# Graph network megakernel: softmax groups of 5, 8 and 4 chunks with a new row layout, and a rebuilt setup

**Profiler page.** How to read it: one execution, slowest core, us unless ns; L and a number is a source line. 1 busy time by engine, 2 the same in 40 slices (tenths; PEclk the granted TensorE clock), 3 DMA queues, 4 the chain that set the end, 5 groups by cost and what they waited for, 6 DMA issues and landing times. The chain is left out here.

```text
span 4683.9 us, 90477 instructions
## 1 busy us (share of the span) xinstructions
PE 3991.2 (85%) x28626; PEld 3405.6 (73%) x28626; DVE 3500.0 (75%) x10718; ACT 2781.0 (59%) x6709; POOL 2592.2 (55%) x2460
## 2 busy tenths in 40 slices
PE   2699999999998998899699789858889778779997
PEld 1588888888896655577567556647779778679996
DVE  6688888888896444577477579957669758869997
ACT  0366666666675555477557659967734323347876
POOL 0577777777500000567277276527677377367774
PEclk8799999999999999999799799969999889889999
DMA  1555557777643333355334335533346434412221
GB/s 51 171 156 160 163 185 234 250 242 247 216 162 126 93 95 95 90 153 153 93 92 125 99 89 147 146 83 98 96 131 175 135 85 132 118 52 70 70 70 51
DMA packets 670976, 608.98 MB, mean 130 GB/s; under 512 B 76246, under 2 KB 531369, under 8 KB 669552
## 3 DMA queue, kind: packets, MB, share of 16 engines
q1 hardware_dynamic: 587392, 451.97, 30.7%
q0 software_dynamic: 83184, 152.34, 12.5%
HBM read 272.23 MB, written 334.57 MB: 130 GB/s over the span
## 5 line engine op out<-in xcount | busy, mean ns | idle before, releaser
L1060 POOL DMA_INDIRECT work<-table,grow x1176 | 1338.0, 1138 | 1443.6 <-SPq L355 979.8
L365 PE MATMUL bank<-ident,work 128*128 128x128 f32 x6664 | 992.3, 284 | 317.1 <-ACT work L1593 50.9
L365 PEld LDWEIGHTS bank<-ident,work 128*128 128x128 f32 x6664 | 780.1, 146 | 467.1 <-issue 146.5
L912 ACT ACTIVATE work<-bank 128x512 f32<-128x512 f32 x882 | 515.7, 596 | 314.3 <-PE bank L376 195.1
L376 PE MATMUL bank<-gS,work 128*128 128x128 f32 x3528 | 508.6, 290 | 28.8 <-ACT work L1490 23.3
L376 PEld LDWEIGHTS bank<-gS,work 128*128 128x128 f32 x3528 | 454.7, 201 | 49.3 <-ACT work L1490 32.8
L370 PEld LDWEIGHTS bank<-ident,work 128*128 128x128 f32 x2548 | 323.5, 152 | 183.2 <-issue 145.6
L795 POOL DMA_INDIRECT work<-in_x,work x392 | 383.3, 978 | 122.8 <-issue 112.7
L1071 DVE TENSOR_TENSOR_SCAN work<-same,work 128x512 f32<-128x512 uint8 x343 | 435.3, 1269 | 5.0 <-SPq L355 4.1
L1513 DVE TENSOR_TENSOR_SCAN work<-same,work,bank 128x512 f32<-128x512 uint8 x258 | 328.9, 1275 | 124.4 <-PE bank L370 85.4
L370 PE MATMUL bank<-ident,work 128*128 128x128 f32 x2548 | 374.3, 292 | 54.6 <-issue 34.4
(11 more groups left out here) (329 smaller groups left out, 8800.0 us busy)
## 6 DMA issues: line engine op xcount, KB each, us to landing
table<-work SPq DMA_DIRECT2D x931, 256.0 KB, 2.6
work<-table SPq DMA_DIRECT2D x245, 256.0 KB
work<-own SPq DMA_DIRECT2D x147, 256.0 KB, 2.9
work<-in_x SPq DMA_DIRECT2D x98, 256.0 KB, 3.3
out<-work SPq DMA_DIRECT2D x98, 256.0 KB
own<-work SPq DMA_DIRECT2D x98, 256.0 KB
work<-table,grow POOLq DMA_INDIRECT x1176, 3.1
work<-in_dst_all SPq DMA_DIRECT2D x8, 1568.5 KB, 6.3
```

The lines of the kernel that those rows point to most:

```text
L365: ins = nc.tensor.transpose(dst[:, j * P:(j + 1) * P], src[:, j * P:(j + 1) * P], ident[:, :])
L912: ins = nc.scalar.activation(d[buf][l], bank[l][:, :], ACT.Copy)
L1060: pool.indirect_dma_start(rows(into)[:, j, :], None, table[number][0:TAB + EP if layer == "heads" else TAB, :], bass.IndirectOffsetOnAxis( ...
```

**Starting point.**

| | before |
|---|---|
| median of 3 runs | 4682.37 us (4673.4 to 4698.16) |
| profiled execution | 4685.71 us, span 4683.9 us |
| TensorE matmul busy | 3991.2 us, 85% |
| TensorE weight load busy | 3405.6 us, 73% |
| VectorE busy | 3500.0 us, 75% |
| ScalarE busy | 2781.0 us, 59% |
| GpSimd busy | 2592.2 us, 55% |
| mean granted TensorE clock | 0.929 of full |
| DMA | 608.98 MB, mean 130 GB/s |

**Reference program.**

```python
def _L0_gnn_ref(z, edge_weight, src, dst, Wm, bm, W1, b1, W2, b2):
    msgs = z[dst] @ Wd + z[src] @ Ws + edge_weight[:, None] * ww + bm
    agg = where(deg > 0, segment_max(msgs, dst), 0)
    return relu(z @ W1a + agg @ W1b + b1) @ W2 + b2
def _L1_gnn_ref(x, ei, W_src, W_dst, att, bias):      # 3 layers, one head, self loops added
    for l in range(3):
        xs, xd = x @ W_src[l], x @ W_dst[l]
        e = leaky_relu(xs[src] + xd[dst], 0.2) @ att[l]
        a = exp(e - segment_max(e, dst)[dst])
        alpha = a / (segment_sum(a, dst)[dst] + 1e-16)
        x = relu(segment_sum(alpha[:, None] * xs[src], dst) + bias[l])
    return x
def _L2_gnn_ref(x, src, dst, weight, bias):           # mean over the incoming edges
    return concatenate([segment_sum(x[src], dst) * inv_deg, x]) @ weight.T + bias
def _L3_gnn_ref(x, ei, ...):                          # 3 GAT layers of 4 heads, self loops added
    # scores a_src[src] + a_dst[dst] by head, leaky relu, softmax over each destination's edges,
    # weighted sum; the last layer has 128 outputs by head and takes the mean of the heads
x = _layernorm(x + _L0(x)); x = _layernorm(x + _L1(x)); x = _layernorm(x + _L2(x)); x = _layernorm(x + _L3(x))
```

**Modification.** The groups of the softmax layers are no longer 7 chunks each: there are still seven, of 5, 8, 8, 8, 8, 8 and 4 chunks. A score row now lies at partition 32 x tile + 8 x head + place in the group, and each tile of 128 edges is scored by a matmul of 32 weight columns into its own quarter of the output (`tile_position`). All softmax layers use all 128 rows; the values at the ends of rows are brought into edge order by two more copies in each of the chain's steps m2 and s2. The buffers of the rings grow from 24 to 26, and all offsets in `ORDER` are new, with offsets of their own for the last chunks of a layer.

In setup the mask is no longer compared on all partitions: the compact comparison is written to DRAM as one byte an edge and read back onto 128 partitions by one DMA. The flags of the softmax are made in the first edge layer, with fewer steps, and the chain of the slot map and that of the weight products alternate on VectorE and TensorE.

```diff
-GC = 7
-GROUPS = [(q * GC, q * GC + GC) for q in range(NG)]
+def group_sizes():
+    ends = [5, 4]
+    middle = ECH - sum(ends)
+    n = -(-middle // 8)
+    return ends[:1] + [middle // n + (k < middle % n) for k in range(n)] + ends[1:]
...
-    "gat2_0": (66, 352,
+    "gat2_0": (64, 352,
...
+        "fequal:dve:700 fwide0:pe:760 fwide0:dve:820 fwide1:pe:880 fwide1:dve:940 fwide2:pe:1000 ..."
...
-            for n in range(SETUP_MASK):
-                if n >= 2:
-                    sp.wait_ge(s_mask, n - 1)
-                    settle(sp, s_sync)
-                sp.dma_start(mbuf[n % 2], a["dst_all"][n * MB:n * MB + MB + 1].partition_broadcast(P)).then_inc(s_mk[n % 2], 16)
+            sp.wait_ge(s_set, V_SET.index("cont") + 1)
+            settle(sp, s_sync)
+            sp.dma_start(compact(mask_row), compact_sb(cont8)).then_inc(s_mk, 16)
+            sp.wait_ge(s_mk, 16)
+            settle(sp, s_sync)
+            sp.dma_start(same[:, 0:EP], mask_row.partition_broadcast(P)).then_inc(s_mk, 16)
-        V_SET = ("clear ends q0b q0e q1b q1e tot rf0 rf1 rf2 rf3 rf4 rf5 fr turned lin").split()
-        P_SET = ("rrow q0r q0c q1r q1c tr rp0 rp1 rp2 rp3 rp4 rp5 fr turn lin").split()
+        V_SET = "clear lines heads cont ends q0b asd q0e gB q1b V3m q1e turned tot lin".split()
+        P_SET = "heads rrow q0r turn q0c q1r q1c lin tr".split()
...
-            def put_flags(n, nm):
-                reached(f"rf{n}")
-                pe_done(dve, f"rp{n}")
-                for g0 in range(0, NG, 3):
-                    g1 = min(g0 + 3, NG)
-                    link(v.tensor_copy(flag[nm][:, g0:g1, :],
-                                       bank[g0 // 3][:, 0:(g1 - g0) * GW].rearrange("p (g j) -> p g j", j=GW)))
-            for n in range(SETUP_MASK):
-                dve.wait_ge(s_mk[n % 2], (n // 2) * 16 + 16)
-                v.tensor_tensor(same[:, n * MB:(n + 1) * MB], mbuf[n % 2][:, 1:MB + 1],
-                                mbuf[n % 2][:, 0:MB], ALU.is_equal).then_inc(s_mask, 1)
...
+        def flags_vector(dve, name):
+            v = nc.vector
+            flat = [w.rearrange("p g j -> p (g j)") for w in (cc[:, :, :], wmark, wrun)]
+            if name == "equal":
+                link(dve, v.memset(wcc, 1.0))
+                v.tensor_tensor(wcc[:, :, 1:GW], own_dst[:, :, 1:GW], own_dst[:, :, 0:GW - 1], ALU.is_equal).then_inc(s_fv, 1)
+                return
+            dve.wait_ge(s_ft, F_PE.index(name) + 1)
...
             def row_ends(op):
-                v.tensor_tensor_scan(erow[:, 1:hp + 1], frow[:, g, 0:hp], x[0:1, 0:hp], 0.0, ALU.mult, op)
...
+                v.tensor_tensor_scan(lrow[:, 0:P], frow[:, g, :], x[0:1, 0:P], 0.0, ALU.mult, op)
...
+                v.tensor_copy(by_place(erow[:, 0:P]), by_line(lrow[:, 0:P]))
+                v.tensor_copy(by_place(erow[:, P:2 * P]), by_line(lrow[:, P:2 * P])).then_inc(CV, 1)
...
         def score(pe, layer, i, terms, to):
-            for t in range(TILES):
-                at = PADC - k0 - t
-                for n, (pad, of) in enumerate(terms):
-                    ins = nc.tensor.matmul(to[0:hp, 0:P], pad[:, at:at + hp], of[:, t * P:(t + 1) * P],
-                                           start=j0 == 0 and t == 0 and n == 0,
-                                           stop=j0 == GC - 1 and t == TILES - 1 and n == len(terms) - 1)
+            for n, (pad, of) in enumerate(terms):
+                for t in range(TILES):
+                    ins = nc.tensor.matmul(to[32 * t:32 * t + 32, 0:P], pad[:, PADC - place:PADC - place + 32], of[:, t * P:(t + 1) * P],
+                                           start=i == lo and n == 0, stop=i == hi - 1 and n == len(terms) - 1,
+                                           tile_position=(0, 32 * t))
```

**Outcome.** The edit saved 3.5% of the run time.

The changed kernel takes 4521.97 us (median of 4 runs, 4517.56 to 4524.8) against 4688.0 us for the kernel before on the same chip: a ratio of 0.9647, with a 95% interval of 0.9618 to 0.9677. The forecast was 4524 us.

A forecast was written before the change was run, and what follows sets the result against it. The prediction took a serial setup with no other engine working, and softmax layer ends where combining runs alone, as the bounds; 4682 - 88 (setup) + 12 (flags) - 82 (softmax) = 4524 us, range 4435 to 4610 us.

The forecast's parts named there:

- The setup: Serial setup before dense and map phases: flags (49.4 us) and mask (36.6 us) leave the path, ending near 62 us, 88 less.
- The flags in the first edge layer: First edge layer, VectorE and TensorE nearly full: the flags come back there in a shorter form, adding 12 us.
- The short first and last groups: Six softmax layers: last group of 4 saves 14 us, first group of 5 saves 3; 17 a layer, 102 us.
- the price of a chunk at the end: End of gat2_0: the seven last chunks take about 60 us, 8.6 us each.
- the move of the last chunks: Softmax layer ends: three chunks of combining move into the full part at perhaps 4 us each, saving 14 us a layer.
- the worth of the earlier start: Softmax layer starts: a first group of 5 starts the first chain some 10 us earlier, of which 3 count.
- The price of the layout: Softmax layers: 20 us taken off the gain for two added copies in m2 and s2 and the chain on 128 rows.
- new offsets as the way to lose time: Static orders fit worse: 0.6 us more wait per engine in 294 softmax chunks, 176 us, about 4780 us; slower by over 0.5%: 0.04.
- -88 + 12 - 82: Whole kernel: setup 88 us less, first-layer flags 12 more, softmax layers 82 less, from 4682 to 4524 us.
- The narrow scores: 4-head layers: narrower weight loads were left at zero gain.

**Why the total came out right, and most of its steps did not.**

The main cause of the 166 us is the setup, which is 87 us shorter. The other 79 us hang on the new offsets, the numbers that fix the order of work on each engine: with the old offsets put back into the changed kernel the first edge layer and the six softmax layers took 129 us more, and the new offsets of the first edge layer shortened it by 56 us in the kernel before. The groups of 5, 8 and 4 saved nothing that can be told.

**The setup: right.** The forecast let setup fall from 150 to about 62 us, since the flags (49 us) and the mask (37 us) leave a path on which every engine waits, and it took that saving as one for one. GpSimd's first scatter came at 63.07 us instead of 150.00. With the mask made by compares again, setup took 39.8 us more and the kernel 39.5 us more. The flags' share was not run alone; that they left the path is seen in the trace, which is done with setup at 63 us.

**The flags in the first edge layer: the layer was misjudged.** The forecast added 12 us for the flags and took the layer as it was otherwise. The layer takes 372.1 us with the flags and the new offsets, and 357.2 us in the kernel before with the new offsets of that layer and no flags: 15 us, which would make the flags' price about right. (It is not isolated: with the old offsets the layer took 398.1 us with the flags and 413.1 without.) What the forecast left out is that the offsets alone save 56 us there (413.1 to 357.2). Before, TensorE waited 46 times, 46.5 us in all, for the load of the chunk's gathered rows, and with the new offsets only for the first. The waits of that phase in the trace of before show it, and the forecast did not price them. So the layer went down by 41 us instead of up by 12.

**The short first and last groups: wrong.** The step was that with a last group of 4 three chunks of combining, 8.6 us each at the end of a layer, move into the full part at about 4 us each, with 3 us for the earlier start: 17 us a layer, 102 us in all. With seven groups of 7 chunks put back into the changed kernel, and nothing else, the kernel took 4512.4 us, a ratio of 0.9616 to the kernel before against 0.9647 with 5, 8 and 4, no difference that can be told. Three things in the step failed: the price of a chunk at the end, the move of the last chunks, and the worth of the earlier start.

The price: 8.6 us was 60 us over seven chunks. In the trace of before, the end of gat2_0 takes 45 us from the last weights, and ScalarE weights the first and the seventh of the last chunks at

```profile
2263.56 1.28 ACT L1482 ACTIVATE work<-work,alc 128x128 f32<-128x128 f32 x4
...
2294.36 1.27 ACT L1482 ACTIVATE work<-work,alc 128x128 f32<-128x128 f32 x4
```

so that one follows another after 5.1 us. The thin end holds few matmuls, but its chunks go by faster than in the full part, where seven take 48 us with the scoring of seven others beside them.

The move: the chunks did not leave the end. From the last gather to the end of the layer the six layers take 493 us with 5, 8 and 4, and 492 with seven 7s: in gat2_1, 8 chunks are combined behind the last weights with a last group of 4 and 7 with a last group of 7. A short last group has to wait until the group of 8 ahead of it is combined. Besides, four of the six layers run backwards and end with the group of 5.

The start: the first weights come earlier by more than was counted, 288 us in all six layers instead of 375. But when they come, GpSimd has gathered only about 9 chunks a layer instead of 12, and the stretch from there to the last gather is 77 us longer (1671 instead of 1594). The saved time was not idle time.

**The price of the layout, and what paid it.** The forecast took off 20 us for the added copies and the chain on 128 rows. The new layout with the old offsets and seven 7s costs 63 us in the six layers, three times that. The new offsets give back 81 us at seven 7s (2541 to 2461 us) and 103 us at 5, 8 and 4 (2555 to 2452). In gat2_0 and gat2_1 together that is 102 and 89 us; the other four layers together lose 21 us by them and gain 14. With the old offsets in the changed kernel it took 4662.17 us, a ratio of 0.9977: with the 87 us of setup still saved, nearly the whole gain was gone. The forecast had named new offsets as the way to lose time; they were what kept it.

So the sum was -88 + 12 - 82, and the phases say -87 for setup, -12 for dense, -41 for the first layer, -27 for the softmax layers and +1 for mean. That the total of 4524 us came out is luck for all but the setup: the 55 us missing in the softmax layers turned up, for other reasons, in the first layer (53 us) and the dense phase (12 us).

**The narrow scores: left at zero, and worth about 30 us.** The forecast gave nothing for the narrower weights in the 4-head layers. Four matmuls on 32 weight columns each, side by side, replace four on 128. In gat4_0 the 392 matmuls with the weights `dstp` went from

```profile
L1362 PE MATMUL bank<-work,dstp 128*128 128x128 f32 x392 | 76.8, 278 | 0.0
```

to

```profile
L1475 PE MATMUL bank<-work,dstp 128*32 128x128 f32 x392 | 21.7, 297 | 0.0
```

One takes about as long as before (278 and 297 ns), and four overlap: 3.5 times less busy time. By the Trainium skill, "TensorE: Matmul & The Clock Gate", section "Measured speedup vs the span model", three column tiles side by side gave 2.38 times; this trace agrees in that there is an overlap, and four give 3.5 times less busy time here, in f32 with 128 moving columns. TensorE's busy time fell by 63 us in gat4_0 and 54 us in gat4_1, and the layers changed by -8 and +5 us. With these scores on 128 columns again, gat4_0 took 20 us more, heads 13 us more and gat4_1 the same, and the kernel 30 us more. In gat4_1 VectorE is busy for 272 of 348 us and TensorE for 221.

**What stays open.** Why heads is 31 us longer. Taken one after the other, layout (+7), group sizes (+16) and offsets (+9) each add a part; in the other order, with the offsets changed at seven 7s, the offsets add 23 and the sizes 2. So in this layer the new offsets cost time with either group sizes. Its visible wait is VectorE's for the loads of the residual rows, before and after:

```profile
DVE work L1866 <- DMA work<-own: 2.2, 3, 1.5
```

```profile
DVE work L1984 <- DMA work<-own: 27.5, 15, 3.6
```

With the old offsets it is 5.4 us and the layer 8.5 us shorter, so it explains that part at most. The 12 us of the dense phase, whose code is the same, and 15 us of the first layer (398 us with the old offsets and the flags, 413 before without flags) are not explained either. That cheaper scoring made TensorE stand before the product with the next layer's matrix is a reading of its waits in gat2_1; no run isolates it.

**What to carry to other kernels.**

In a kernel with a fixed order of work, a cheaper step does not show until the order is spaced anew: relaid softmax layers with the old offsets were 63 us slower although TensorE had 35 us less to do in gat2_1 alone, and with new offsets 18 us faster than before. Before pricing a change of structure, read the waits of every phase that is touched for loads or stores that stand behind others in a queue; the first layer held 56 us of that for an edit of numbers. A serial setup on which all engines wait is worth its full length, here 87 us; the thin start of a pipelined layer is not, as long as work is done ahead in it (87 us less there, 77 us more behind it). A short last group does not shorten the end while the group ahead of it is still in work. And a stretch in which an engine is half idle is not thereby slow: take the price of a chunk from the time between two of them.

**What the runs showed of the hardware.**

In gat4_1 the mean granted TensorE clock was 0.74 with narrow scores, when TensorE was busy for 221 of 348.4 us, and 0.92 with wide ones, when it was busy for 273 of 347.6 us: a lower clock, and no longer layer. In the first edge layer, where TensorE is busy for 370 of 413 us, the clock did matter: without the waits for loads it was 1.00 instead of 0.94, and matmul time for the same number of instructions fell from 370 to 349 us, so that taking away some 36 us of waits shortened the layer by 56 us. By the Trainium skill, "TensorE: Matmul & The Clock Gate", section "What's actually happening", the clock has the levels 1.2 and 2.4 GHz and activity lifts the throttle. By that rule the clock should rise where the waits go, and this trace agrees: a mean of 0.94 became 1.00, the upper level throughout.

The DMA that reads one row of 25088 bytes onto 128 partitions took the place of eight loads of 4-byte destinations and eight compares of 3.4 us, at an issue of 0.33 us on the queue, and no engine waited for it in setup (SyncE waited 1.4 us for the store of the row ahead of it).
